# A routed two-layer block on one core: the first four output placements ahead of the second scatter, expert numbers packed eight to a word

### What does this kernel compute?

```python
x = x + attention(layernorm(x))            # x: 2 batches x 1024 tokens x 128
x = x + ffn(layernorm(x))                  # per batch:
    scores = softmax(x @ gate_w.T)         # 8 experts
    top_scores, sel = top_k(scores, 2)
    order = argsort(sel_flat, stable=True) # tokens grouped by expert
    y = (silu(xs @ w1[e]) * (xs @ w3[e])) @ w2[e]      # H = 256, each row by its expert
    out = zeros.at[token].add(y * score)
```

### What does the change do?

The placements of batch 0's tiles 0 to 3 are issued on GpSimd between the two scatters. Their destination rows (`output_rows(0)`) are computed on VectorE in the third tile of the pipeline, after batch 1's slots and table, and no longer after the eighth. The table of expert numbers holds eight 3-bit numbers in one integer, three words per batch; TensorE's sequencer loads three words per batch (for batch 0 before the first tile, for batch 1 in tile 19) and takes the numbers out by shift and mask. The table takes two more VectorE instructions per batch.

```diff
+FIRST_PLACES = 4
-AHEAD = 6
+PACK = 8
+WORDS = -(-ST // PACK)
...
-            def place_outputs(b):
+            def place_outputs(b, first, end):
                 pool.wait_ge(dest_ready, b + 1)
-                for t in range(ST):
+                for t in range(first, end):
...
             inv_std(GROUPS + 3)
+            place_outputs(0, 0, FIRST_PLACES)
             scatter(1)
-            for b in range(NB):
-                place_outputs(b)
+            place_outputs(0, FIRST_PLACES, ST)
+            place_outputs(1, 0, ST)
...
                 link(nc.vector.tensor_reduce(tabf, cmpj, AXX, ALU.add))
-                nc.vector.tensor_scalar(tab[:, b * ST:(b + 1) * ST], tabf, float(E - 1), None,
-                                        ALU.min).then_inc(table_ready, 1)
+                link(nc.vector.scalar_tensor_tensor(out=tabf, in0=tabf, scalar=float(E - 1),
+                                                    in1=c[0:1, C_PACK:C_PACK + WORDS * PACK],
+                                                    op0=ALU.min, op1=ALU.mult))
+                link(nc.vector.tensor_reduce(packed, tabf.rearrange("p (w j) -> p w j", j=PACK), AXX, ALU.add))
+                nc.vector.tensor_copy(tab[:, b * WORDS:(b + 1) * WORDS], packed).then_inc(table_ready, 1)
...
                 if t == 1:
                     choose_second()
+                if t == 2:
+                    output_rows(0)
...
-            output_rows(0)
             loop(PEELED, Y_PLACES + 2, PEELED - 2)
...
-            def experts_of(first, n):
-                _, e = nc.values_load_multi_w_load_instructions(
-                    tab[0:1, bass.ds(first, n)], ...)
-                return e
+            def experts_of(b):
+                pe.wait_ge(table_ready, b + 1)
+                _, words = nc.values_load_multi_w_load_instructions(
+                    tab[0:1, bass.ds(b * WORDS, WORDS)], ...)
+                return [(words[j // PACK] >> (3 * (j % PACK))) & (E - 1) for j in range(ST)]
...
-            pe.wait_ge(table_ready, 1)
-            ex = list(experts_of(0, AHEAD))
+            ex = experts_of(0)
...
-                if t + AHEAD == ST:
-                    pe.wait_ge(table_ready, NB)
-                if t + AHEAD < SLOT_TILES:
-                    ex += experts_of(t + AHEAD, 1)
+                if t + QUAD == ST:
+                    ex += experts_of(1)
```

More of the change, by code:

```diff
@@ L51 @@
 C_ID, C_TRI, C_DESC, C_LT, C_DEST, C_EMPTY, C_J = 0, 128, 256, 264, 328, 344, 344 + ST
-C_COLS = C_J + ST
+C_PACK = C_J + WORDS * PACK
+C_COLS = C_PACK + WORDS * PACK
 def constants():
@@ L66, in constants @@
     c[:, C_EMPTY:C_EMPTY + ST] = np.arange(ST) * P + np.arange(P)[:, None]
-    c[:, C_J:C_J + ST] = np.arange(ST)
+    c[:, C_J:C_J + WORDS * PACK] = np.arange(WORDS * PACK)
+    c[:, C_PACK:C_PACK + ST] = float(E) ** (np.arange(ST) % PACK)
     return c
@@ L166, in build @@
         dest = sb("output_rows", [P, SLOT_TILES], U32)
-        tab = sb("tile_expert", [1, SLOT_TILES], I32)
+        tab = sb("tile_experts_packed", [1, NB * WORDS], I32)
         oT = xnT[:, 0:GW]
@@ L177, in build @@
         gb_row = gb[0:1, :, :].rearrange("p b d -> p (b d)")
-        cmpj = gb_row[:, 0:ST * E].rearrange("p (j e) -> p j e", e=E)
-        tabf = gb_row[:, ST * E:ST * (E + 1)]
+        cmpj = gb_row[:, 0:WORDS * PACK * E].rearrange("p (j e) -> p j e", e=E)
+        tabf = gb_row[:, WORDS * PACK * E:WORDS * PACK * (E + 1)]
+        packed = gb_row[:, WORDS * PACK * (E + 1):WORDS * PACK * (E + 1) + WORDS]
         prod = meanb[:].rearrange("p (k t e) -> p k t e", k=K, e=E)
@@ L754, in tile_table @@
                 link(nc.vector.tensor_tensor(ends[:], base[:], tiles_e[:], ALU.add))
-                link(nc.vector.tensor_tensor(cmpj, ends[0:1, :].unsqueeze(1).to_broadcast([1, ST, E]),
-                                             c[0:1, C_J:C_J + ST].unsqueeze(2).to_broadcast([1, ST, E]), ALU.is_le))
+                j = c[0:1, C_J:C_J + WORDS * PACK].unsqueeze(2)
+                link(nc.vector.tensor_tensor(cmpj, ends[0:1, :].unsqueeze(1).to_broadcast([1, WORDS * PACK, E]),
+                                             j.to_broadcast([1, WORDS * PACK, E]), ALU.is_le))
                 link(nc.vector.tensor_reduce(tabf, cmpj, AXX, ALU.add))
-                nc.vector.tensor_scalar(tab[:, b * ST:(b + 1) * ST], tabf, float(E - 1), None,
-                                        ALU.min).then_inc(table_ready, 1)
+                link(nc.vector.scalar_tensor_tensor(out=tabf, in0=tabf, scalar=float(E - 1),
[3 more added lines that the diff above has]
+                nc.vector.tensor_copy(tab[:, b * WORDS:(b + 1) * WORDS], packed).then_inc(table_ready, 1)
             def combine(t):
@@ L848, in _, with output_rows @@
             tile_table(0)
+            def output_rows(b):
+                for k in range(len(CHUNKS)):
+                    dve.wait_ge(rows_loaded[b][k], 16)
+                nc.vector.tensor_tensor(dest[:, b * ST:(b + 1) * ST], rows_in[b][:, :, D], c[:, C_EMPTY:C_EMPTY + ST],
+                                        ALU.max).then_inc(dest_ready, 1)
             def hidden(t, u):
@@ L1090, in _ @@
                     do(kind, n)
-            def experts_of(first, n):
-                _, e = nc.values_load_multi_w_load_instructions(
-                    tab[0:1, bass.ds(first, n)], engines=[mybir.EngineType.PE], min_val=0, max_val=E - 1,
-                    skip_runtime_bounds_check_because="the table is cut off at the last expert")
-                return e
+            def experts_of(b):
+                pe.wait_ge(table_ready, b + 1)
+                _, words = nc.values_load_multi_w_load_instructions(
+                    tab[0:1, bass.ds(b * WORDS, WORDS)], engines=[mybir.EngineType.PE], min_val=0,
+                    max_val=E ** PACK - 1,
+                    skip_runtime_bounds_check_because="each octal digit is cut off at the last expert")
+                return [(words[j // PACK] >> (3 * (j % PACK))) & (E - 1) for j in range(ST)]
             def slotT(t):
```

### Where does the old version spend its time?

How to read it: one execution, slowest core, us unless ns; L and a number is a source line. 1 busy time by engine, 2 the same in 40 slices (tenths; PEclk the granted TensorE clock), 3 DMA queues, 4 the chain that set the end, 5 groups by cost and what they waited for, 6 DMA issues and landing times.

```text
span 214.0 us, 3599 instructions
## 1 busy us (share of the span) xinstructions
PE 174.0 (81%) x1071; PEld 138.8 (65%) x1071; DVE 136.9 (64%) x408; ACT 102.3 (48%) x254; POOL 118.1 (55%) x137
## 2 busy tenths in 40 slices
PE   8579759999989599998079799999999999995000
PEld 3248547999977399896056677777777777883000
DVE  2977989755769987786344974455444555497224
ACT  2144648456566453661127345555555555565022
POOL 1686904692228602777620057777777777777700
PEclk9999999999999969999956969999999999999555
DMA  6999990101000000111190001115811127123263
GB/s 223 373 250 157 161 170 13 49 5 49 0 0 3 2 0 0 58 56 51 38 277 9 0 25 52 62 49 153 232 60 53 51 66 237 56 74 100 74 186 122
DMA packets 19760, 19.23 MB, mean 90 GB/s; under 512 B 1856, under 2 KB 16832, under 8 KB 19616
## 3 DMA queue, kind: packets, MB, share of 16 engines
q1 hardware_dynamic: 15872, 12.37, 25.0%
q0 software_dynamic: 2496, 5.13, 7.5%
q10 hardware_dynamic: 1376, 1.52, 2.2%
HBM read 9.80 MB, written 9.21 MB: 89 GB/s over the span
## 4 chain that ended last, share of the span: by engine, by line
PE 54%; DVE 18%; POOL 13%; issue 6%; DMA 5%; ACT 2%; POOLq 1%; ACTq 0%; DVEq 0%
PE S L1133 11%; POOL xs L399 7%; DVE x_normed L619 6%; PE S L1120 5%; PE S L1118 4%; PE S L1119 4%; POOL placed L409 4%; PE PT L1125 4%; PE PT L1003 3%; PE PT L1103 2%; PE MI L937 2%; PE MI L938 2%; PE MI L939 2%; DVE pT_lo L651 2%; PE S L937 2%
## 5 line engine op out<-in xcount | busy, mean ns | idle before, releaser
L409 POOL DMA_INDIRECT placed<-probs_and_stage,output_rows x46 | 44.1, 958 | 14.0 <-issue 12.2
L852 DVE TENSOR_TENSOR x_normed_T<-x_normed_T,S 128x256 f32<-128x256 f32 x46 | 19.3, 420 | 30.5 <-ACT x_normed_T L545 30.4
L1133 PE MATMUL S<-w_rows,probs_and_stage 128*128 x184 | 32.5, 300 | 1.4 <-ACT probs_and_stage L553 1.1
L1133 PEld LDWEIGHTS S<-w_rows,probs_and_stage 128*128 128x128 f32 x184 | 24.5, 193 | 13.6 <-issue 13.1
L399 POOL DMA_INDIRECT xs<-x_normed,slots x16 | 15.8, 986 | 29.4 <-DVE slots L749 25.2
L553 ACT COPY probs_and_stage<-PT 128x256 f32<-128x256 f32 x46 | 17.2, 374 | 22.8 <-PE PT L1125 22.8
L651 DVE TENSOR_TENSOR pT_lo<-PT,pT_hi 128x512 fp32r<-128x512 f32 x32 | 20.5, 681 | 8.0 <-ACT pT_hi L477 7.9
L477 ACT CAST pT_hi<-PT 128x512 fp32r<-128x512 f32 x32 | 17.4, 591 | 16.7 <-PE PT L1003 16.7
L545 ACT ACTIVATE x_normed_T<-S 128x256 f32<-128x256 f32 x46 | 17.7, 384 | 15.1 <-PE S L1120 15.0
L1118 PE MATMUL S<-w_hi,e_hi 128*128 x46 | 22.8, 497 | 0.0
L644 DVE TENSOR_REDUCE neg_max<-S 128x1 f32<-128x1024 f32 x16 | 19.5, 1217 | 1.5 <-PE S L939 1.3
(11 more groups left out here) (126 smaller groups left out, 385.5 us busy)
## 6 DMA issues: line engine op xcount, KB each, us to landing
xs<-zero SPq DMA_DIRECT2D x2, 1483.5 KB, 22.9
probs_and_stage<-w SPq DMA_DIRECT2D x8, 256.0 KB, 6.0
pT_lo<-xs SPq DMA_DIRECT2D x2, 838.5 KB, 6.5
w_rows<-w SPq DMA_DIRECT2D x1, 1024.0 KB, 8.9
s_tokens<-placed SPq DMA_DIRECT2D x4, 256.0 KB, 4.1
out<-x_tokens SPq DMA_DIRECT2D x8, 128.0 KB
sT_hi<-placed ACTq DMA_DIRECT2D x4, 256.0 KB, 3.8
pT_lo<-xs SPq DMA_DIRECT2D x2, 387.0 KB, 4.1
```

Source lines behind the costliest of these rows:

```text
L409: nc.gpsimd.indirect_dma_start(placed[b][:, :], bass.IndirectOffsetOnAxis(ap=dest[:, i:i + 1], axis=0), y[:, i % Y_PLACES, :], None).then_ ...
L1133: ins = pe.matmul(S[:, 1, u * GW:u * GW + D], hT[:, u, k * P:(k + 1) * P], w2s[:, bass.ds(e, 1), k, :].rearrange("p a n -> p (a n)"), star ...
```

### How fast was the old version?

| what | us |
|---|---|
| median of 3 runs (lowest to highest) | 217.09 (215.93 to 218.36) |
| the profiled execution's own time | 215.84 |
| its span | 214.0 |
| busy in the span: PE / DVE / POOL / ACT | 174.0 / 136.9 / 118.1 / 102.3 |
| POOL placements (L409), 46 | 44.1 busy, 14.0 idle before them |
| POOL scatters of both batches (L399) | 29.4 idle before them, 25.2 of it on DVE slots |

### What was predicted before the run?

The prediction took GpSimd's stream of 62 scatters and placements as the bound, starting 1.6 us later: 217.09 + 1.6, less a little for loads gone from the first tiles, gave 218.6 us, range 216.2 to 221.0.

### Faster or slower?

The edit cost 0.79% of the run time.

The changed kernel takes 218.75 us (median of 20 runs, 217.43 to 224.26) where the kernel before, run beside it, takes 217.74 us (20 runs). The ratio is 1.0079, with a 95% interval of 1.0047 to 1.0110: slower by 0.8%, or 1.7 us, which is clear of noise but less than 2%. The ratio is taken from fast runs alone; the medians, of all 20 runs each, differ by only 1.0 us, the lower end of what its interval allows (1.0 to 2.4 us). The profiled executions differ by 1.7 us: a span of 215.7 us against 214.0.

A forecast was written before the change was run, and what follows sets the result against it.

The forecast's parts named there:

- What bounds the end: GpSimd: 62 scatters and placements run back to back, one every 1.26 us; only the start of this stream can matter.
- The start: GpSimd's stream waits for VectorE's destination rows, ready at 125.9 us, and starts near 126.2, 1.6 us later.
- The two more operations of the packed table: VectorE, after the table's former end at about 125.3 us: two more small operations of some 0.25 us each.
- The gap isn't filled: GpSimd before its stream: the 14 us gap stays unfilled, as the stream now starts on the later destination rows.
- The stall of TensorE: TensorE near 154 us: batch 1's rows, requested near 152.8, land some 3 us after; a free stall of about 2 us.
- The last tile: Last output tile, with the later table: comes near 199.5 us, still ahead of GpSimd.
- The packed table: TensorE's tiles: packed numbers may shorten a tile's issue but bring nothing to the end.
- The two risks named for it: First tiles: saved loads bring slots 2.5 us earlier, time 216.2 us; or unpacking 23 numbers delays by a microsecond or two.
- The sum: Whole kernel: 217.09 + 1.6, less a little for loads gone from the first tiles, gives 218.6 us.
- The little that the loads gone from the first tiles were to save: First tiles, TensorE's sequencer: loads gone take a little off the sum; no separate size given.

### Why was the prediction right?

**What bounds the end.** The prediction said that GpSimd's row of 16 scatters and 46 placements is the bound, and that only its start can matter. It held. In the changed kernel no placement from the fifth on had to wait for its tile (the least margin is 4.98 us), and none of the 62 operations started later than 1.27 us after the one before it, but for the second (1.40). With the packed table kept and the old order put back, the last output tile was ready 4.9 us sooner and the time stayed at 1.0007 of the kernel before. The Trainium skill, page DMA: Bandwidth & Descriptors, section Issuing engine by pattern, gives indirect transfers to GpSimd; the traces agree in that all 62 are in GpSimd's timeline, one behind the other, and no run here tried them elsewhere.

**The start.** The prediction put the start of the row 1.6 us later, because the first placement needs destination rows that VectorE computes behind batch 1's slots and table. It measured 1.68 us (126.26 against 124.58), and the last placement 1.75 us. This is the main cause of the slowdown. The row used to wait for the slots, which are ready at 124.40 in the changed kernel; now it waits for the destination rows, ready at 125.97, and of these 1.57 us the table takes most. With the new order alone and the table of single numbers the start came 1.14 us later, measured from the slots, and the kernel took 219.78 us against 217.53; its ratio (1.0122, 6 runs) is larger than this accounts for, and that stays open. The two more operations of the packed table, which the prediction also counted, make up the other 0.43 us. When the destination rows were computed some 10 us earlier, with the four placements left in front of the scatter, the stretch from the slots to the last placement fell to 77.96 us, against 79.30 in the changed kernel and 77.66 before, and the kernel took 217.98 us (1.0017 of before, 0.9971 to 1.0064).

**The gap isn't filled.** GpSimd stood idle for 14 us before the change, but only output tile 0 exists ahead of batch 1's slots (copied at 121.50 us), and in the changed kernel no destination rows do. With the destination rows computed early and just one placement put into the gap, the kernel took 216.51 us, 0.995 of before. Four would need output tiles 1 to 3, and these were ready at 126.2 to 128.0 us.

**The stall of TensorE.** The later scatter was to make TensorE wait for batch 1's rows, without cost to the end. The mechanism was right and the size was off: about 2 us were expected, 4.04 us measured, plus a stretch at 1.2 GHz behind it. The missing term is the packed table. It shortened a tile from 1.683 to 1.491 us, so TensorE came to batch 1's first tile some 2 us sooner and waited for the same rows. With the order alone, and the single numbers kept, the stall was 1.61 us. The Trainium skill, page TensorE: Matmul & The Clock Gate, Part 1, says that the chip sets this clock by how busy the engine has been lately; the trace agrees in that the granted clock was 1.00 ahead of the stall and 0.72 in the 12 us that hold it.

**The last tile.** It was expected near 199.5 us and was ready at 198.2, since the faster tiles made up part of the stall. Its placement began at 203.53, so both are off the path that sets the end.

**The packed table.** Its shorter tiles were said to bring nothing to the end, and they brought nothing: with the old order it took 1.0007 of before. Its only mark on the end is the 0.43 us above, since its operations stand ahead of the destination rows. The two risks named for it, a gain or a loss of some microseconds in the first tiles, both failed to show: batch 1's slots came at 124.23 us against 124.12 before. Unpacking 23 numbers ahead of the first tile delayed nothing that can be seen: the transpose that opens the tiles started at 110.78 us, 110.74 before.

**The sum.** 217.09 + 1.6, less a little, gave 218.6 us; 218.75 was measured. That the two lie so close is partly luck: beside the changed kernel the one before measured 217.74 us, 0.65 above the median of three that the sum starts from. The shift is the better test. A shift of 1.5 us was forecast; the medians moved by 1.0, the ratio gives 1.7 and the profiled executions 1.7. The little that the loads gone from the first tiles were to save didn't show.

### What carries over to other kernels?

Where one engine runs a fixed row of operations without a gap to the end, take its first start, its count and its pace: a change that alters none of these brings nothing, however busy the others are, and moving an operation ahead helps only if all that it waits for is there before the event that released the row. List those inputs with their times first; here one output tile of four was ready, and its destination rows were not. A faster neighbour of such a row (here TensorE, by 11% a tile) doesn't shorten it; here it only waited longer for the rows that the row delivers.

### What did the runs show of the hardware?

- Taking the expert number from a register by shift and mask, and not with a load per tile, took the late issue of the down product from 13.1 us in 40 cases to 3.2 us in six; with the old order it was 3.4 us in six. Decoding 23 numbers at once in the pipeline's tile 19 shows as one gap, of 0.60 us, ahead of a down product at 148.67 us.
- An indirect DMA of 128 rows keeps GpSimd for 0.96 us, and the next begins 0.30 us later, for a scatter and a placement alike, and whether TensorE is busy or stalled: 1.266 us apiece before and 1.267 after. The first of the row takes 1.10 to 1.14 us.
- Three executions have a stall of TensorE at batch 1's first tile. In the 12 us from 150 to 162 the mean granted clock was 1.00 with the stall of 1.61 us, 0.86 with that of 2.49 us and 0.72 with that of 4.04 us.
- The event ahead of the row (batch 1's slots) fell between 124.04 and 125.52 us in the six profiled executions, though the edits hardly touch what is ahead of it. TensorE's granted clock in the first tiles varied too: from 118 to 122 us it was 0.73 in the run with one placement in the gap and 1.00 in the others. A difference of 1 us is better read from that event on than from the start of the span.
